# Graph layers on one core: query and residual rows in one gather, edge chunks in a half-forward, half-backward order

## The diff under test

Query rows and residual rows (the node's input to the last layer norm with the output bias) are stored side by side in one DRAM tensor, and attention gathers both in one indirect transfer of 4 KB rows per edge. For that, edges and output rows need one order: in the attention stage the first 64 edges of a chunk stand forward and the last 64 backward, so that the last edge, whose sums are carried, stands in row 64. The convolution stage keeps its backward matrix for itself and makes the folded one beside it in two more comparisons. The setup makes the tables for the folded order. The gathered pairs have a ring of 12 buffers, for which the early weights are freed ahead of the attention stage, and the attention loops are unrolled 12 times instead of 6. ScalarE turns between edge order and folded order in two halves, when it copies the scores and when it takes the exponential. The diff is cut; where a ring of six is addressed, the rest of it writes `at(t, s)` for `t[s.slot]` and DEPTH for RING.

```diff
@@ -171,10 +171,10 @@
...
-    xb_dram = nc.dram_tensor("xb_dram", [NODES, D], F32, kind="Internal").ap()
-    q_dram = nc.dram_tensor("q_dram", [NODES, D], F32, kind="Internal").ap()
+    qx_dram = nc.dram_tensor("qx_dram", [NODES, 2 * D], F32, kind="Internal").ap()
...
+    HALF = P // 2
...
@@ -226,6 +224,11 @@
...
+        early = ExitStack()
+        sb = tensors(early, "early")
+        for name in ("conv", "q", "k", "v"):
+            split[name] = (sb(f"w_{name}_hi", [P, KC, D], F32R), sb(f"w_{name}_lo", [P, KC, D], F32R))
...
@@ -312,34 +316,36 @@
...
+                        dve.tensor_copy(folded_win[i][:, 0:HALF], win[i][:, 0:HALF]).then_inc(reversed_ready, 1)
+                        dve.tensor_copy(folded_win[i][:, HALF:P], win[i][:, HALF:P][:, ::-1]).then_inc(reversed_ready, 1)
...
                         dve.tensor_copy(cols[i][:, :], bank[i][:, 0:CHUNKS]).then_inc(cols_ready, 1)
-                    dve.wait_ge(cols_ready, 4)
-                    dcol, dback, dnext, scol = cols
+                    dve.wait_ge(cols_ready, 5)
+                    dcol, dnext, scol, dback, dback_next = cols
...
-                    dve.tensor_tensor(not_last[:, :], dback[:, :], dnext[:, :], ALU.is_equal).then_inc(table_step, 1)
...
-                    dve.tensor_tensor(index_f[:, :, 1], dcol[:, :], below[:, :], ALU.add).then_inc(table_step, 1)
-                    dve.memset(index_f[:, :, 3], 0.0).then_inc(table_step, 1)
...
+                    dve.tensor_tensor(not_last[0][:, :], dcol[:, :], dnext[:, :], ALU.is_equal).then_inc(table_step, 1)
+                    dve.tensor_tensor(not_last[1][:, :], dback[:, :], dback_next[:, :], ALU.is_equal).then_inc(table_step, 1)
...
-                    dve.tensor_tensor(index_f[:, :, 0], scol[:, :], below[:, :], ALU.add).then_inc(table_step, 1)
...
-                    dve.scalar_tensor_tensor(back_f[:, :], not_last[:, :], BIG, dback[:, :], ALU.mult, ALU.add).then_inc(table_step, 1)
...
-                    dve.tensor_tensor(index_f[:, :, 2], back_f[:, :], below[:, :], ALU.add).then_inc(table_step, 1)
+                    dve.tensor_tensor(index_f[:, :, 0], scol[:, :], below[1][:, :], ALU.add).then_inc(table_step, 1)
+                    dve.tensor_tensor(index_f[:, :, 1], dcol[:, :], below[0][:, :], ALU.add).then_inc(table_step, 1)
+                    dve.scalar_tensor_tensor(last_f[0][:, :], not_last[0][:, :], BIG, dcol[:, :], ALU.mult, ALU.add).then_inc(table_step, 1)
+                    dve.scalar_tensor_tensor(last_f[1][:, :], not_last[1][:, :], BIG, dback[:, :], ALU.mult, ALU.add).then_inc(table_step, 1)
...
+                    dve.tensor_tensor(index_f[:, :, 2], last_f[1][:, :], below[2][:, :], ALU.add).then_inc(table_step, 1)
+                    dve.tensor_tensor(index_f[:, :, 3], last_f[0][:, :], below[0][:, :], ALU.add).then_inc(table_step, 1)
...
                     dve.memset(index_f[0:1, :, 0:2], BIG).then_inc(table_step, 1)
...
+                    dve.memset(index_f[0:1, :, 3:4], BIG).then_inc(table_step, 1)
...
                     dve.tensor_copy(edge_index[:, :, :], index_f[:, :, :]).then_inc(table_step, 1)
...
@@ -790,7 +797,10 @@
...
                         wait_landed_before(dve, same_stored, s)
-                        dve.tensor_scalar(same[u][:, :], window[u][:, ::-1], dst_col[:, bass.ds(s.n, 1)], None, ALU.is_equal).then_inc(same_ready, 1)
+                        own = dst_col[:, bass.ds(s.n, 1)]
+                        dve.tensor_scalar(same_folded[u][:, 0:HALF], window[u][:, 0:HALF], own, None, ALU.is_equal)
+                        dve.tensor_scalar(same_folded[u][:, HALF:P], window[u][:, HALF:P][:, ::-1], own, None, ALU.is_equal)
+                        dve.tensor_scalar(same[u][:, :], window[u][:, ::-1], own, None, ALU.is_equal).then_inc(same_ready, 1)
                         dve.tensor_scalar(at(same_first, s)[:, :], window[u][:, ::-1], window[u][:, 0:1], None, ALU.is_equal).then_inc(first_ready, 1)
...
@@ -741,7 +748,7 @@
                     def store_same(s):
...
-                        sp.dma_start(same_dram[bass.ds(s.n * P, P), :], same[s.slot][:, :]).then_inc(same_stored[s.slot], 16)
+                        sp.dma_start(same_dram[bass.ds(s.n * P, P), :], same_folded[s.slot][:, :]).then_inc(same_stored[s.slot], 16)
                     steps(sp, CHUNKS + LAG, RING, lambda s: staged(CHUNKS, s, ((load, 0), (store_same, -LAG))), peel_last=LAG, peel_rings=2)
...
@@ -1086,7 +1096,7 @@
                     def store_biased(s):
...
-                        sp.dma_start(node_rows(xb_dram, s), at(xb, s)[0:r, :]).then_inc(at(xb_stored, s), 16)
+                        sp.dma_start(node_rows(qx_dram, s)[:, D:2 * D], at(xb, s)[0:r, :]).then_inc(at(xb_stored, s), 16)
...
@@ -1191,7 +1201,7 @@
...
-                        act.dma_start(node_rows(q_dram, s), at(qo, s)[0:r, :]).then_inc(at(q_stored, s), 16)
+                        act.dma_start(node_rows(qx_dram, s)[:, 0:D], at(qo, s)[0:r, :]).then_inc(at(q_stored, s), 16)
...
@@ -1299,46 +1309,45 @@
...
-            RING, AHEAD = 6, 5
+            RING, DEPTH, AHEAD = 12, 6, 5
             LAG = 9
...
-            qe = [sb(f"qe{i}", [P, D]) for i in range(RING)]
-            kve = [sb(f"kve{i}", [P, 2 * D]) for i in range(RING)]
...
+            qx = [sb(f"qx{i}", [P, 2 * D]) for i in range(RING)]
+            kve = [sb(f"kve{i}", [P, 2 * D]) for i in range(DEPTH)]
...
-            xr = [sb(f"xr{i}", [P, D]) for i in range(3)]
...
-            q_got, kv_got, scattered = sems("q_got", RING), sems("kv_got", RING), sems("scattered", RING)
...
+            qx_got, kv_got, scattered = sems("qx_got", RING), sems("kv_got", DEPTH), sems("scattered", DEPTH)
...
@@ -1377,29 +1386,22 @@
                     limit = pool.to_reg(N - 1)
                     def gather(s):
-                        u = s.slot
-                        wait_before(pool, summed, s, RING)
-                        pool.indirect_dma_start(out=qe[u][:, :], out_offset=None, in_=q_dram[0:N, :],
+                        wait_before(pool, z_ready, s, RING)
+                        pool.indirect_dma_start(out=qx[s.slot][:, :], out_offset=None, in_=qx_dram[0:N, :],
                                                 in_offset=bass.IndirectOffsetOnAxis(ap=edge_index[:, s.n, 1:2], axis=0),
-                                                bounds_check=limit, oob_is_err=False).then_inc(q_got[u], 16)
-                        pool.indirect_dma_start(out=kve[u][:, :], out_offset=None, in_=kv_dram[0:N, :],
+                                                bounds_check=limit, oob_is_err=False).then_inc(qx_got[s.slot], 16)
+                        wait_before(pool, summed, s, DEPTH)
+                        pool.indirect_dma_start(out=at(kve, s)[:, :], out_offset=None, in_=kv_dram[0:N, :],
                                                 in_offset=bass.IndirectOffsetOnAxis(ap=edge_index[:, s.n, 0:1], axis=0),
-                                                bounds_check=limit, oob_is_err=False).then_inc(kv_got[u], 16)
-
-                    def gather_residual(s):
-
-                        if s.reaches(3):
-                            pool.wait_ge(z_ready, s.n - 2)
-                        pool.indirect_dma_start(out=at(xr, s)[:, :], out_offset=None, in_=xb_dram[0:N, :],
-                                                in_offset=bass.IndirectOffsetOnAxis(ap=edge_index[:, s.n, 2:3], axis=0),
-                                                bounds_check=limit, oob_is_err=False).then_inc(at(xr_got, s), 16)
+                                                bounds_check=limit, oob_is_err=False).then_inc(at(kv_got, s), 16)
                     def inverse_roots(s):
                         if s.slot % ROOTS != ROOTS - 1:
                             return
-                        cols = slice(s.slot - ROOTS + 1, s.slot + 1)
-                        wait_before(pool, res_ready, s, RING)
+                        last = s.slot % DEPTH
+                        cols = slice(last - ROOTS + 1, last + 1)
+                        wait_before(pool, res_ready, s, DEPTH)
                         pool.wait_ge(veps_ready, s.n + 1)
                         pool.tensor_tensor(rstd[:, cols], veps[:, cols], minus_half[:, 0:ROOTS], ALU.pow).then_inc(rstd_ready, ROOTS)
@@ -1407,46 +1409,43 @@
...
-                        pool.indirect_dma_start(out=out, out_offset=bass.IndirectOffsetOnAxis(ap=edge_index[:, s.n, 2:3], axis=0),
+                        pool.indirect_dma_start(out=out, out_offset=bass.IndirectOffsetOnAxis(ap=edge_index[:, s.n, 3:4], axis=0),
...
-                    for i in range(RING):
...
+                    for i in range(DEPTH):
                         pool.memset(weight[i][:, :], 1.0).then_inc(cleared, 1)
...
-                        pool.wait_ge(rows_cleared, 2 * (n + 1))
+                        pool.wait_ge(rows_cleared, DEPTH + n + 1)
...
-                    for i in range(3):
-                        pool.memset(xr[i][:, :], 0.0).then_inc(cleared, 1)
```

(69 more changed lines are left out.)

103 lines of the change are left out of this document (48 added, 55 removed).

## What the kernel has to compute

```python
# layer 0, cut
msg = xn[edge_index[0]]
agg = jax.ops.segment_sum(msg, edge_index[1], num_segments=N)
agg = agg / jnp.maximum(deg, 1.0)[:, None]
conv_out = jax.nn.relu(agg @ W_conv + b_conv)
...
# layer 1: attention over the edges of each target node
q = (s @ Wq.T + bq).reshape(M, H, Dh)
kv = (s @ Wkv.T + bkv).reshape(M, H, 2 * Dh)
k, v = (kv[..., :Dh], kv[..., Dh:])
a = jnp.einsum('ehc,ehc->eh', q[tgt], k[src]) * scale
a_max = jax.ops.segment_max(a, tgt, num_segments=M)
ex = jnp.exp(a - a_max[tgt])
denom = jax.ops.segment_sum(ex, tgt, num_segments=M)
attn = ex / denom[tgt]
o = jax.ops.segment_sum(attn[..., None] * v[src], tgt, num_segments=M)
return o.reshape(M, C) @ Wo.T + bo
# around each layer: x = _layernorm(x + layer(x))
```

## The kernel as it stood

| | |
|---|---|
| measured, median of 3 | 2116.32 us (2115.91 to 2124.47) |
| the profiled execution's own time | 2113.83 us |
| its span in the profile | 2112.0 us |
| TensorE busy | 1809.5 us, 86% |
| VectorE busy | 1645.9 us, 78% |
| GpSimd busy | 1257.1 us, 60% |
| ScalarE busy | 757.0 us, 36% |
| DMA | 422.65 MB, mean 200 GB/s |
| GpSimd issuing the query gather (L1382) | 99 times, mean 1069 ns |
| GpSimd issuing the key/value gather (L1385) | 99 times, mean 1011 ns |
| GpSimd issuing the residual gather (L1393) | 99 times, mean 1199 ns |
| GpSimd issuing the scatter (L1410) | 99 times, mean 1065 ns |

### Profiler output for the unedited kernel

How to read it: one execution, slowest core, us unless ns; L and a number is a source line. 1 busy time by engine, 2 the same in 40 slices (tenths; PEclk the granted TensorE clock), 3 DMA queues, 4 the chain that set the end, 5 groups by cost and what they waited for, 6 DMA issues and landing times. The chain is left out here.

```text
span 2112.0 us, 33321 instructions
## 1 busy us (share of the span) xinstructions
PE 1809.5 (86%) x7998; PEld 1313.8 (62%) x7998; DVE 1645.9 (78%) x3665; ACT 757.0 (36%) x1808; POOL 1257.1 (60%) x1187
## 2 busy tenths in 40 slices
PE   3956999999994659999999999999499888888884
PEld 1422787888871138777777777777266555555563
DVE  5668888888886958778777787777689888887883
ACT  3232211111113512222222222222167666666665
POOL 3667577777774624443334433343477777777874
PEclk9888999999996769999999999999699999999998
DMA  7867566667755735555665555654567777766662
GB/s 249 301 222 246 148 186 191 199 195 191 194 164 165 228 126 202 200 201 198 204 209 198 200 199 204 208 198 163 180 203 221 221 218 220 221 215 215 215 212 76
DMA packets 214552, 422.65 MB, mean 200 GB/s; under 512 B 29813, under 2 KB 69145, under 8 KB 214505
## 3 DMA queue, kind: packets, MB, share of 16 engines
q0 software_dynamic: 61776, 184.99, 27.8%
q1 hardware_dynamic: 130200, 175.69, 25.5%
q10 hardware_dynamic: 22528, 61.45, 9.3%
HBM read 263.26 MB, written 181.42 MB: 211 GB/s over the span
## 5 line engine op out<-in xcount | busy, mean ns | idle before, releaser
L1125 POOL TENSOR_TENSOR qkv_rstd<-qkv_veps,qkv_minus_half 128x1 f32<-128x1 f32 (+1 forms) x79 | 43.4, 549 | 338.8 <-DVE qkv_veps L1252 338.8
L1183 ACT ACTIVATE qkv_x<-qkv_z,qkv_nmr,qkv_rstd 128x512 f32<-128x512 f32 (+1 forms) x79 | 64.4, 816 | 432.5 <-DVE qkv_nmr L1257 432.5
L936 ACT ACTIVATE conv_hi<-conv_total_T 128x512 fp32r<-128x512 f32 x99 | 62.4, 631 | 286.2 <-DVE conv_total_T L805 268.5
L475 POOL TENSOR_TENSOR stats_y_first<-stats_xs,stats_relu_row 128x512 f32<-128x512 f32 (+1 forms) x79 | 120.1, 1540 | 46.5 <-DMA y_dram<-stats_y_first 35.8
L1510 DVE SCALAR_TENSOR_TENSOR attend_z<-bank,attend_xr 128x512 f32<-128x512 f32 x99 | 68.5, 691 | 94.2 <-DMA attend_xr<-xb_dram,kept_edge_index 71.7
L601 PE MATMUL bank<-stats_xsq,kept_ones 128*128 128x512 f32 (+1 forms) x158 | 96.9, 741 | 52.0 <-ACT stats_xsq L586 51.7
L1262 DVE TENSOR_TENSOR qkv_lo<-bank,qkv_hi 128x512 fp32r<-128x512 f32 (+1 forms) x79 | 54.2, 686 | 104.2 <-ACT qkv_hi L1189 104.2
L1393 POOL DMA_INDIRECT attend_xr<-xb_dram,kept_edge_index x99 | 118.7, 1199 | 26.7 <-issue 19.9
L1410 POOL DMA_INDIRECT out_dram<-attend_res,kept_edge_index x99 | 105.4, 1065 | 48.3 <-issue 27.7
L755 POOL DMA_INDIRECT conv_xg<-in_x,kept_edge_index x99 | 106.8, 1079 | 45.3 <-issue 21.0
L492 DVE TENSOR_TENSOR stats_x_sum<-stats_x_sum,stats_xs 128x512 f32<-128x512 f32 (+1 forms) x79 | 98.6, 1249 | 44.5 <-DMA stats_xs<-in_x 38.9
(11 more groups left out here) (248 smaller groups left out, 5277.8 us busy)
## 6 DMA issues: line engine op xcount, KB each, us to landing
kv_dram<-qkv_kvo ACTq DMA_DIRECT2D x78, 512.0 KB
stats_xs<-in_x SPq DMA_DIRECT2D x78, 256.0 KB, 3.8
y_dram<-stats_y_first SPq DMA_DIRECT2D x78, 256.0 KB
sums_y<-y_dram SPq DMA_DIRECT2D x78, 256.0 KB, 3.0
qkv_yb<-y_dram SPq DMA_DIRECT2D x78, 256.0 KB, 4.2
qkv_xc<-in_x SPq DMA_DIRECT2D x78, 256.0 KB
xb_dram<-qkv_xb SPq DMA_DIRECT2D x78, 256.0 KB, 2.0
q_dram<-qkv_qo ACTq DMA_DIRECT2D x78, 256.0 KB
```

The costliest lines, as they stand in the source:

```text
L475: pool.tensor_tensor(at(y_first, s)[0:r, :], xs[s.slot][0:r, :], relu_row[0:r, :], ALU.add).then_inc(filled, 1)
```

## A guess before measuring

GpSimd's four indirect transfers per chunk were taken to set attention's pace, with TensorE's 4.87 us the next limit. From 2116 us, 72 us less in attention and 6 us more elsewhere gave 2050 us, range 2020 to 2085 us.

## Timing with the edit

Run time went down by 3.0%.

The kernel after takes 2053.28 us, the median of four runs (2048.45 to 2054.40), beside 2116.11 us before (2112.42 to 2124.47): a ratio of 0.9696, 95% interval 0.9666 to 0.9725, or some 63 us less. The profiled execution took 2052.19 us.

A forecast was written before the change was run, and what follows sets the result against it.

The forecast's parts named there:

- The main cause: Attention: GpSimd sets the pace; removing one of four indirect transfers per chunk saves it 1.23 us plus a 0.27 us gap.
- A wider row costs no issue time: Attention, GpSimd: the merged gather of 4 KB rows should cost no more than the 2 KB one, issued in 1.03 us.
- The rival that the row only came late: Attention: the experiments' rival, residual gather issued too late; issuing it earlier would give about 2050 us; no chance given.
- The period: Attention: 5.83 us per chunk falls to 5.1 us, 0.73 us times 99 chunks, about 72 us less.
- the clears and the table setup together: Longer table setup and clearing: 2 us added to the whole.
- Convolution: Convolution stage: two more half comparisons per chunk, some 0.3 us of VectorE each chunk, 4 us added in all.
- The DMA engines: Attention: busy share rises from 0.71 to 0.83 at 5.1 us per chunk, which should hold as rows are fetched ahead.

## Looking back

### Why the prediction was right, and which of its terms were not

**The main cause.** Attention went from 551.6 to 486.0 us because GpSimd issues three indirect transfers per chunk instead of four. The prediction named GpSimd as what sets the pace and the removed transfer as the gain, and the runs bear it out. With the residual gather alone left out of the old kernel, attention takes 483.7 us and the whole 2052.57 us. With one more gather put into the new kernel that moves next to no bytes, attention takes 541.2 us and the whole 2108.63 us. In the old kernel GpSimd's busy times (280.0 us) and the gaps ahead of its instructions filled all of the 350 us from 1640 to 1990 us, with 3.9 us of waits for others. In the new one it was busy for 248.5 us and waited for 47.9 us ahead of its scatters.

**A wider row costs no issue time.** Forecast about 1.03 us for the merged gather; it measured 1.06 us, and a gather whose row numbers are nearly all out of bounds 1.05 us. The Trainium skill says in "DMA: Bandwidth & Descriptors", section "SWDGE vs HWDGE vs iDMA", that software on GpSimd computes the descriptors for such a transfer before a DMA engine moves anything. The trace fits that, since the time on GpSimd does not follow the bytes.

**The rival that the row only came late.** VectorE's wait in the old kernel was for the residual row's transfer, which looks like a gather issued too late. Issued three chunks earlier with a ring of six, it left the kernel at 2108.98 us, and VectorE waited for the key/value row instead. Attention gained 6.9 us that way. With query and residual split into two gathers, both far ahead, attention was at 544.3 us. So about 7 of the 66 us are lateness and the rest is GpSimd's time for the fourth transfer.

**The period, right by two errors that met.** The prediction took 5.83 us per chunk before and 5.1 us after, 72 us in all. The stage became 65.6 us shorter, 0.67 us per chunk. Both periods were taken too long, by 0.20 and 0.14 us, and in the difference most of that cancels, which is luck. The new period is 4.96 us, better than forecast: TensorE is busy for 193.87 of 200 us, 4.81 us per chunk, so the engines hand work to each other with almost no loss. The old one was worse read: 5.83 us is right for the stretch from 1700 to 1900 us, but the stage as a whole took 551.6 us for 98 steps, 5.63 us each. The old kernel started at full pace, as its own row shows (stretch in us; busy time and count of TensorE, its weight loads, VectorE, ScalarE and GpSimd; clock, DMA share, GB/s):

```profile
1540.00:1600.00 60.00, 58.23 (x266) 39.90 (x265) 57.53 (x158) 41.91 (x136) 46.62 (x43) 1.00 0.72 218
```

At 22 matmul instructions per chunk, 266 are 12.1 chunks, 4.96 us each. GpSimd's 43 instructions, at four transfers and a third of a small product per chunk, are only 9.9 chunks, so the others lived on rows gathered in advance. In the next two stretches of 50 us the period was 5.47 and 5.76 us: as the lead was used up, GpSimd set the pace. A period read in the middle of a stage must not be multiplied by all of its chunks.

**Storing side by side: no term of the forecast, it gave 9 us.** The projection stage went from 706.3 to 697.3 us. The rows' distance did it. With query rows 4 KB apart in the old kernel, and the projection otherwise as before, it takes 697.1 us and the whole 2104.91 us against 2114.82 us. ScalarE issues the query and the key/value store. With both tensors' rows at the same distance, a register operation of 43 ns ahead of the key/value store is not there (by its place, an address calculation; once for each of 68 tiles). In each of these tiles ScalarE then issues the store 0.71 us after the start of the addition that it waits for, instead of 0.84 us, and its copy for the next product, which stands behind that store, comes earlier. VectorE's wait for this copy falls from 89.7 us (67 tiles) to 82.4 us (68 tiles) between 792 and 1400 us. 0.13 us in 68 tiles are 8.8 us, nearly the whole gain. Why an operation of 43 ns costs 0.13 us stays open.

**The start of attention: 8.3 us lost, where the prediction gave 2 us to the clears and the table setup together.** The ring of 12 buffers of 4 KB rows has 18 clears of 1024 elements on VectorE. Before there were 12, half of them of only 512 elements. The first clear and the first product of VectorE, before and after (start, length), are 9.6 and 19.1 us apart:

```profile
1499.38 0.48 DVE L1434 MEMSET attend_qe<- 1x512 f32 x1 [3.92 <-PEq L232]
...
1508.95 0.67 DVE L1442 TENSOR_TENSOR attend_qk<-attend_qe,attend_kve 128x512 f32<-128x512 f32 x1
...
1493.70 0.91 DVE L1432 MEMSET attend_kve<- 1x1024 f32 x1 [4.04 <-PEq L235]
...
1512.81 0.67 DVE L1441 TENSOR_TENSOR attend_qk<-attend_qx,attend_kve 128x512 f32<-128x512 f32 x1
```

With the clears in another order, in which GpSimd's first gather comes 5.4 us earlier (counted from GpSimd's first clear), this stretch of VectorE stayed at 19.1 us and the whole was 2051.38 us. The Trainium skill says in "VectorE: DVE Perf Modes", section "Zero memsets can be issued as uint32 (trn2)", that a clear takes one cycle per element whatever the type. The time does go with the elements here: a clear on one partition took 0.91 us for 1024 elements and 0.48 us for 512. Both are of one type; other types no run here shows.

**Convolution: forecast 4 us, nothing to be seen.** The prediction took 0.3 us of VectorE per chunk for the two half comparisons, and that size was right. They are listed with 249 and 321 ns, but neighbouring instructions overlap in these records: from 422 to 528 us, about 26 chunks, VectorE's busy time rose from 88.75 to 95.70 us, 0.27 us per chunk. The idle time took them up: VectorE stood idle ahead of the rectified row for 61.4 us in the whole stage before and for 37.2 us after. What the prediction added, 4 us on the stage, did not come. Convolution takes 402.2, 406.0, 402.9 and 401.5 us in the old kernel and three variants of it without the comparisons, and 403.6, 404.6, 402.7 and 399.8 us in the new kernel and three variants with them.

**The DMA engines.** The prediction had them 0.83 busy in attention; measured were 0.81 and 266 GB/s. The median from issue to landing of the key/value gather rose from 4.8 to 5.5 us without holding up attention, as rows are fetched chunks ahead.

The terms as measured: -65.6 in attention, -9.0 in the projection, +8.3 at attention's start, and +4.7 for the other stretches together, of which +2.7 lie ahead of convolution. That is -61.6 us between the two profiled executions. The forecast of 2050 us was right in its cause, GpSimd's fourth transfer. That it came within 4 us of 2053.28 us is in part luck: the unforeseen gain of 9.0 us in the projection made up for attention's gain, forecast 6.4 us too large, and the start of attention, undersized by some 6 us, was partly covered by convolution, which grew by 1.4 us instead of 4.

### What to carry to other kernels

Where GpSimd issues indirect transfers for every tile, count them: each cost 1.0 to 1.2 us and a gap of 0.3 us here, whether it moved 512 KB or hardly a byte, so rows that are needed by the same index should lie side by side and come in one. Before calling a wait for a transfer latency, add up the issuer's busy times and gaps: if they fill the stretch, an earlier issue only moves the wait to the next gather. And read a period both at the start and in the middle of a stage, since buffers filled ahead hide the slowest engine for a while.

### What the runs showed of the hardware that I had not expected

- An indirect gather whose row numbers are all out of bounds but for the number 0 occupied GpSimd for 1047 ns, as long as one that moves 512 KB (1050 ns in the same run).
- Giving one DRAM tensor the same row distance as another that the same engine stores to took a register operation of 43 ns out of ScalarE's queue. The store followed the addition that it waits for after 0.71 us instead of 0.84 us, and a stage of 706 us became 9 us shorter.
- A clear of one partition's 1024 elements occupied VectorE for 0.91 us, with 0.16 us to the next; 18 of them stood 19.1 us ahead of the stage's first product.
- The lengths of neighbouring VectorE instructions overlap: two comparisons listed with 0.57 us together added 0.27 us per chunk to VectorE's busy time.
